# LayerNorm variance in a transformer layer: squares of two tiles added on GpSimd before TensorE sums them

## The diff under test

After the square of an odd tile, GpSimd adds it to the square of the even tile before it, in bf16 and in place, and a new semaphore counts these sums. TensorE sums four tiles per section instead of eight: the pair that ends in tile m-2 after the matmuls of tile m = 3, 5 and 7, and the last pair after the second group of the next stage. VectorE's scaling waits for the sums where it waited for the squares.

```diff
                     g.tensor_tensor(out=sl(gT[e], m, 512), in0=ya, in1=ya, op=ALU.mult).then_inc(g_sq, 1)
+                    if m % 2:
+                        g.wait_ge(g_sq, c1(gg, b, e) + m + 1)
+                        g.tensor_tensor(out=sl(gT[e], m - 1, 512), in0=sl(gT[e], m - 1, 512), in1=sl(gT[e], m, 512),
+                                        op=ALU.add).then_inc(g_sum, 1)
...
-                def variance(g, b, e, m):
+                def variance(g, b, e, i):
                     k = c1(g, b, e)
-                    t.wait_ge(g_sq, k + m + 1)
-                    if m == 0 and k:
+                    t.wait_ge(g_sum, k // 2 + i + 1)
+                    if i == 0 and k:
                         t.wait_ge(a_ln, ln_before(g, b, e))
-                    mm = t.matmul(VAR, lhsT=onesm[:], rhs=sl(gT[e], m, 512), start=(m == 0), stop=(m == NJ - 1))
-                    if m == NJ - 1:
+                    mm = t.matmul(VAR, lhsT=onesm[:], rhs=sl(gT[e], 2 * i, 512), start=(i == 0), stop=(i == 3))
+                    if i == 3:
                         mm.then_inc(p_var, 1)
...
                         mm.then_inc(p_l1, 1)
-                        if m < 2 and before is not None:
-                            variance(*before, 6 + m)
-                        if m >= 2:
-                            variance(g, b, e, m - 2)
+                        if m == 1 and before is not None:
+                            variance(*before, 3)
+                        if m >= 3 and m % 2:
+                            variance(g, b, e, (m - 3) // 2)
...
                         mm.then_inc(p_l2, 1)
-                        if m < 2 and before is not None:
-                            variance(*before, 6 + m)
+                        if m == 1 and before is not None:
+                            variance(*before, 3)
...
-                            if ss == 0 and before is not None:
-                                variance(*before, 6 + h)
+                            if ss == 0 and h == 1 and before is not None:
+                                variance(*before, 3)
...
-                    v.wait_ge(g_sq, c1(g, b, e) + 8)
+                    v.wait_ge(g_sum, c1(g, b, e) // 2 + 4)
```

More of the change, by code:

```diff
@@ L207, in build @@
         a_y, a_rstd, a_g, a_hb, a_fo, a_rs3 = (sem(n) for n in ("a_y", "a_rstd", "a_g", "a_hb", "a_fo", "a_rs3"))
-        g_tw, g_sq, g_hb, g_o = (sem(n) for n in ("g_tw", "g_sq", "g_hb", "g_o"))
+        g_tw, g_sq, g_sum, g_hb, g_o = (sem(n) for n in ("g_tw", "g_sq", "g_sum", "g_hb", "g_o"))
         p_pq, p_pt, p_vp, p_av = (sem(n) for n in ("p_pq", "p_pt", "p_vp", "p_av"))
```

## What the kernel has to compute

```python
def _layernorm(x, g, b):
    mu = jnp.mean(x, axis=-1, keepdims=True)
    var = jnp.mean(jnp.square(x - mu), axis=-1, keepdims=True)
    return (x - mu) * jax.lax.rsqrt(var + EPS) * g + b
h = x                                   # [8, 4096, 1024]
for blk in range(3):
    y = _qlora_linear(h, ...[2 * blk])      # 1024 x 1024, dequantised, plus LoRA and bias
    y = _layernorm(y, ln_gamma[blk], ln_beta[blk])
    y = jax.nn.gelu(y, approximate=False)
    y = _qlora_linear(y, ...[2 * blk + 1])
    h = y + h
```

## The kernel as it stood

| | before |
|---|---|
| median of three runs | 1813.99 us |
| profiled execution, its own time | 1813.86 us |
| span of its slowest core | 1812.3 us |
| TensorE matmuls busy | 1616.0 us, 89% of the span |
| VectorE busy | 1026.0 us, 57% |
| ScalarE busy | 822.1 us, 45% |
| GpSimd busy | 687.0 us, 38% |
| chain that ended last, by engine | PE 55%, DVE 17%, DMA 11%, issue 9%, POOL 4%, ACT 3% |

### One profiled run, no edit

One profiled execution on the slowest core, in us unless ns is written; L12 is line 12 of the kernel. 1 busy time (PEld: TensorE's weight loads), 2 busy tenths in 40 slices (PEclk: granted clock), 3 DMA queues, 4 the chain that ended last, 5 costly groups with the idle time before them and its releaser, 6 DMA issues.

```text
span 1812.3 us, 29316 instructions; the slowest of 8 cores (1797.0 to 1812.3 us)
## 1 busy us (share of the span) xinstructions
PE 1616.0 (89%) x8816; PEld 774.1 (43%) x8816; DVE 1026.0 (57%) x1817; ACT 822.1 (45%) x1437; POOL 687.0 (38%) x780
## 2 busy tenths in 40 slices
PE   5899899999989989999969999799977999889994
PEld 2454455545444444444434444344433444434442
DVE  1675534444766665667755448464474554844666
ACT  4472314435444433434565446255443454544553
POOL 0000000004785876776604333534334343443334
PEclk9899999999999999999989999899988999999997
DMA  8592201205675775767863001500023000410004
GB/s 233 162 258 70 82 1 42 76 18 152 212 212 153 215 230 157 223 210 216 226 204 116 1 1 48 185 1 1 1 105 128 1 1 24 143 67 1 1 24 163
DMA packets 71670, 197.75 MB, mean 109 GB/s; under 512 B 15072, under 2 KB 15456, under 8 KB 71520
## 3 DMA queue, kind: packets, MB, share of 16 engines
q1 hardware_dynamic: 35808, 98.17, 17.1%
q0 software_dynamic: 31104, 80.94, 15.1%
q10 hardware_dynamic: 4608, 16.78, 3.3%
HBM read 142.46 MB, written 54.53 MB: 109 GB/s over the span
## 4 chain that ended last, share of the span: by engine, by line
PE 55%; DVE 17%; DMA 11%; issue 9%; POOL 4%; ACT 3%; DVEq 1%; ACTq 0%; SPq 0%; POOLq 0%
PE AV L695 8%; PE PQf L752 7%; PE PQf L775 5%; PE AV L618 5%; PE PQf L659 4%; PE AV L659 4%; PE AV L752 4%; DVE yA L1007 3%; PE AV L775 3%; PE PQf L650 2%; DMA sct<-scT 2%; DVE xr L998 2%; PE AV L650 2%; DMA wfs<-wst 2%; DVE xr L1007 2%
## 5 line engine op out<-in xcount | busy, mean ns | idle before, releaser
L695 PE MATMUL AV<-RK,ptr 128*128 128x512 bf16 x1056 | 264.2, 393 | 30.0 <-ACT xr L1210 29.1
L445 POOL DMA_DIRECT2D qwt<-qwT x96 | 58.4, 609 | 422.8 <-PE AV L695 422.8
L517 POOL TENSOR_TENSOR gTA<-yA 128x512 bf16<-128x512 f32 x96 | 99.6, 1040 | 233.2 <-ACT yA L1161 233.1
L517 POOL TENSOR_TENSOR gTB<-xr 128x512 bf16<-128x512 f32 x96 | 114.8, 1203 | 111.8 <-DVE xr L998 111.8
L695 PEld LDWEIGHTS AV<-RK,ptr 128*128 128x128 bf16 x1056 | 99.4, 100 | 131.6 <-issue 45.6
L1188 ACT COPY ptr<-PT 128x512 bf16<-128x512 bf16 (+3 forms) x144 | 77.9, 541 | 164.9 <-PE PT L684 164.7
L488 POOL TENSOR_TENSOR tw<-tw,sct 128x512 f32<-128x512 f32 x96 | 128.6, 1339 | 49.7 <-DMA sct<-scT 39.2
L752 PE MATMUL PQf<-hTbA,RK 128*128 128x512 bf16 x512 | 128.8, 400 | 3.5 <-ACT hTfB L1256 3.5
L659 PE MATMUL PQf<-RK,qT 128*128 128x512 bf16 (+2 forms) x528 | 124.6, 379 | 5.7 <-DVE qT L894 5.7
L998 DVE TENSOR_SCALAR xr<-PQf,b1c 128x512 f32<-128x512 f32 x64 | 47.3, 743 | 133.4 <-PE PQf L752 133.4
L752 PE MATMUL PQf<-hTbB,RK 128*128 128x512 bf16 x512 | 120.9, 379 | 0.0
(11 more groups left out here) (199 smaller groups left out, 3182.5 us busy)
## 6 DMA issues: line engine op xcount, KB each, us to landing
qwt<-qwT POOLq DMA_DIRECT2D x96, 256.0 KB, 4.9
sct<-scT POOLq DMA_DIRECT2D x96, 256.0 KB, 5.7
xr<-x ACTq DMA_DIRECT2D x32, 512.0 KB, 5.2
xr<-x SPq DMA_DIRECT2D x32, 512.0 KB, 5.8
x2s<-xr SPq DMA_DIRECT2D x32, 512.0 KB, 4.0
wfs<-wst POOLq DMA_DIRECT2D x48, 256.0 KB, 5.6
RK<-wfs SPq DMA_DIRECT2D x6, 2048.0 KB, 17.4
h0s<-x2nT SPq DMA_DIRECT2D x32, 256.0 KB, 5.4
```

What stands on the lines that cost most here:

```text
L517: g.tensor_tensor(out=sl(gT[e], m, 512), in0=ya, in1=ya, op=ALU.mult).then_inc(g_sq, 1)
L695: mm = t.matmul(AV1[:, h * 512:(h + 1) * 512], lhsT=ptr[:, (k % 2) * 512 + b * 128:(k % 2) * 512 + (b + 1) * 128], rhs=val(c, b, h), start ...
```

## On the chip

Slower: a run takes 1.6% more time than it did.

The changed kernel takes 1842.92 us, the median of four runs, against 1812.14 us for the kernel before beside it. The ratio is 1.0165, 95% interval 1.0141 to 1.0189: 1.65% slower, about 30 us. Runs in which a die of the chip was disturbed are left out of every ratio (one of the four here; the median of the other three is 1841.51 us), and as the first four experiments had many, only their ratios and traces are told.

A forecast was written before the change was run, and what follows sets the result against it. TensorE was taken to pace A's first layer, a chain through VectorE, GpSimd and TensorE that of B. Terms of -10, +16 and -7 us gave about +9, taken as +6: 1820 us, range 1803 to 1832.

The forecast's parts named there:

- the addition slows VectorE: First layer of B: one addition beside VectorE's scalings fully and one partly, estimated at +1.3 us.
- a sum waits for an addition: First layer of B: the sum behind tile 7 waits for tile 5's square and an addition, about +1.1 us, part returned.
- +1.1 us per block: First layer of B, first two blocks: estimated lengthening net of the 0.85 us saved, counted eight times.
- The saving in A's first layer: Three matmuls less there and one at B's start: about 0.85 us per block, twelve blocks, -10 us.
- the group start: One more tile ahead of TensorE's wait for the first square: about 2 us back, three or four groups, -7 us.
- The rounding: Final sum: about +9 us, taken as +6 us since contention may be smaller than assumed.
- 1.8 us per block: Third block, whose four last sums already wait for GpSimd: estimated loss of +1.8 us, counted four times.

The follow-up runs named there:

- the first four experiments: Against the changed kernel: additions nobody awaits (ratio to before 1.0039); B's sums later (1.0116); pairs in chunk A only (0.9994); A's pairs and B's first two (1.0151).

## Review

### Why the prediction was right and wrong

The forecast of 1820 us named the right direction and two of the right mechanisms, but the change cost 30 us, and 1842.92 us lies above its upper bound of 1832 us. The main cause of the measured outcome is the 96 additions themselves, in two ways, both shown by runs. TensorE waits for the addition: with the additions kept but nobody waiting for them (half of the squares left out of the variance) the loss was 0.39% instead of 1.65%, so the wait is worth 1.26%, about 23 us. And an addition on GpSimd slows VectorE's scalings beside it: two additions of chunk B's squares per block, put into the kernel before with no wait of TensorE behind them, cost 1.03%, about 19 us. Against these stand the saved sums: the two runs just named differ by 0.64%, about 12 us, in favour of the one with half the sums, though it has more additions; that is an estimate across two runs on two chips, good to about 0.4%, and the three terms add up to the measured 1.65% because the third is worked out from the other two. The loss comes with chunk B: with A's squares alone paired the ratio to the kernel before was 0.9994 (0.9922 to 1.0067).

- **That the addition slows VectorE was right, and so was its size.** The forecast took two scalings at 1.29 us alone and 2.13 us beside a square, and estimated +1.3 us per first layer of B. With the two additions alone in the kernel before, the stretch from B's first layer to B's second grew from 32.48 to 33.88 us, +1.40 us, and the scalings' mean went from 998 to 1153 ns. The Trainium skill gives a reason, on the page "SBUF — State Buffer", section "Who interferes with whom": a VectorE instruction with two SBUF inputs contends with a GpSimd instruction that reads SBUF. The trace agrees: 1.29 us without, 2.25 us beside an addition, and the addition itself took 1.51 instead of 1.15 us.

- **That a sum waits for an addition was right, but this term was too small, and it was only one of two paths.** For the sum behind B's tile 7 the forecast charged 1.1 us, part of it returned; its +1.1 us per block, worked back (plus the 0.85 us saved, less 1.3 us for VectorE), allows about 0.65 us. The wait for additions is worth 1.39 us in the stretch from B's first layer to B's second (34.69 us after, 33.30 us with the wait gone). What the forecast missed lies two tiles earlier: TensorE takes the second pair's sum behind tile 5, 3.04 us before that sum is there, and stands in front of matmuls that could have run. In 47 of 64 such stretches its clock then falls to half, and the next tile takes 2.84 us in the chain instead of 1.73 us; in the other 17 the clock stays at its full level, and TensorE stands another 1.3 us at the sum behind tile 7. Both kinds take about as long, 34.69 and 34.60 us, so the two paths end nearly together. With B's sums moved later in TensorE's order the stand and the low clock were gone and the stretch shortened by 0.60 us only, from 34.69 to 34.09 us. With the additions behind tile 5 and 7 taken out but the early sum left, it was 35.26 us where the clock fell and 33.69 us where it did not, near the 33.88 us of VectorE's slowing alone. Either path keeps much of the loss, so curing one shows little.

- **The saving in A's first layer was taken too high.** The forecast gave 0.85 us per block in the first layer of A and at the start of B. A's first layer shortened by 0.40 us, from 15.11 to 14.71 us; with nobody waiting for the additions it was 14.46 us, the full three matmuls of 0.216 us. A quarter of a microsecond went to A's own wait for the additions.

- **The step that failed most is the group start, where a gain was forecast and a loss measured.** The forecast gave back 2 us there, 7 us in all, since one more tile would run ahead of the wait for the first square. The tile did run ahead, but the first layer of A at a group's start grew from 27.22 to 28.79 us, a loss of 1.57 us in the mean of three groups; the first group gained 2.0 us (21.78 after 23.76 us). TensorE's first sum now needs two squares and an addition: it began 4.39 us after the first square (1616.61 to 1621.00 us), 1.30 us before the change (1594.35 to 1595.65 us). And the tile behind it still ran at the low clock, in 3.41 us, exactly as the one before had. On the six cores whose trace has the first sum, it came 3.1 us later behind the first square, and from it to the end of the stage 2.1 us were saved (11.8 to 9.7 us), so the two GpSimd operations cost more than the tile gave back. The rest of the loss is that the first square itself came later, which differs by as much among runs. With nobody waiting for the addition the same stretch took 26.03 us, 2.76 us less than after the change; in all five kernels in which TensorE waits for A's additions it took 27.9 to 29.4 us, in the three in which it does not 26.0 to 27.2 us. In place of -7 us came 3 x 1.57 - 2.0 = +2.7 us.

- **The rounding was wrong.** The sum came to +9 us and was cut to +6 us on the thought that contention may be smaller; it was 1.40 us where 1.3 us had been assumed.

The Trainium skill has a line on the choice of engine, on the page "GPSIMD Engine Reference", section "4.1 Engine selection": elementwise work of two inputs runs about twice as long on GpSimd as on VectorE. The trace agrees roughly: 1.15 us for the addition with VectorE quiet, 0.65 us (1.29 over 2) for one of VectorE's scalings with GpSimd nearly idle, though types and operations differ.

What stays open is how the third block's loss divides, since VectorE's other work there was not varied. The forecast gave it 1.8 us per block; the stretch from B's first layer to B's last stage grew there by 4.07 us in the mean (39.35 to 43.42 us), of which 1.82 us came back before the next group. With the two additions alone in the kernel before it grew by 1.46 us, with all additions and nobody waiting for them by 2.07 us. Open is also what pairing A's squares alone is worth, as the interval of its ratio, 0.9922 to 1.0067, leaves room for a gain or a loss.

### What to carry to other kernels

Work taken from the engine that is busiest on average pays only in the stretches where that engine sets the pace; here the sums saved were worth an estimated 12 us and the operation that replaced them 42 us, because TensorE waited for it and it ran beside the scalings. Before work goes to GpSimd, look in the timeline for what VectorE does at that moment, and count GpSimd's serial operations from the last input to the one who waits. In an engine's fixed order, compare the place of every instruction that waits with the time at which its input arrives: an early place stops work that was ready, and two such paths may end together, so that one must be cured with the other.

### What the runs showed of the hardware that was not expected

- An addition of two bf16 tiles of 128x512 into bf16 takes GpSimd 1.15 us with VectorE quiet, more than the square of an f32 tile of the same size, 1.04 us, although it reads half the bytes. The operations differ too, an addition against a product.
- The slowing is mutual. Two scalings (1.29 us alone) and one addition (1.15 us alone) side by side took 2.25 us and up to 1.67 us.
- The same stand of 3.04 us brought the granted clock down to half in some stretches and not in others: in 47 of 64 in the changed kernel, mostly for 3.4 us, and in 41 of 64 with only the first two pairs of B added. With the stand split into 1.91 and 1.57 us, in the run where nobody waited for the additions, the clock stayed at its full level in 62 of 64.
- What the low clock costs depends on what TensorE would otherwise have waited for: 1.57 us where nothing else was late (35.26 against 33.69 us), 0.1 us where the next sum's addition was late as well (34.69 against 34.60 us).
